# Weighted sums of a graph attention layer: one-hots made on ScalarE, block words loaded four at a time, a wait placed at the addition

**Trace summary.** One profiled execution on the slowest core, in us unless ns is written; L12 is line 12 of the kernel. 1 busy time (PEld: TensorE's weight loads), 2 busy tenths in 40 slices (PEclk: granted clock), 3 DMA queues, 4 the chain that ended last, 5 costly groups with the idle time before them and its releaser, 6 DMA issues. The chain is left out here.

```text
span 6521.2 us, 160966 instructions
## 1 busy us (share of the span) xinstructions
PE 4857.5 (74%) x45499; PEld 3781.0 (58%) x45500; DVE 4858.6 (75%) x11101; ACT 2086.6 (32%) x6090; POOL 4225.5 (65%) x4249
## 2 busy tenths in 40 slices
PE   5666667388888888888888667776676677777775
PEld 3444445277777777777777556644444464444444
DVE  5777775589888988889888754567777756666665
ACT  1001002166666666666666400211000111001001
POOL 5777774177777777777777245267777727777771
PEclk8888888699999999999999899988888887777777
DMA  3333332133333333333333166222222212222221
GB/s 108 92 92 91 93 91 62 47 91 94 91 92 91 89 92 91 92 90 90 91 92 91 43 170 184 69 73 72 72 72 72 73 39 70 69 69 69 69 69 36
DMA packets 401393, 545.13 MB, mean 84 GB/s; under 512 B 144934, under 2 KB 283318, under 8 KB 401180
## 3 DMA queue, kind: packets, MB, share of 16 engines
q0 software_dynamic: 193920, 331.22, 20.9%
q1 hardware_dynamic: 207388, 212.84, 11.6%
HBM read 464.79 MB, written 78.90 MB: 83 GB/s over the span
## 5 line engine op out<-in xcount | busy, mean ns | idle before, releaser
L797 POOL DMA_INDIRECT e_rows<-tab,e_idx x2424 | 2291.1, 945 | 813.9 <-issue 697.4
L1066 POOL DMA_INDIRECT acc<-tabx,a_idx x1616 | 1686.2, 1043 | 871.7 <-issue 468.0
L842 PE MATMUL e_wps<-e_w,e_hidT 64*128 64x192 f32 (+1 forms) x4848 | 792.4, 461 | 876.8 <-DVE e_hidT L913 874.1
L842 PEld LDWEIGHTS e_wps<-e_w,e_hidT 64*128 64x128 f32 x4848 | 539.6, 250 | 1080.9 <-DVE e_hidT L913 967.8
L827 PE MATMUL e_win<-e_feat,e_ohy 128*32 128x96 f32 (+1 forms) x19392 | 1027.7, 330 | 22.1 <-DVE e_feat L907 19.5
L827 PEld LDWEIGHTS e_win<-e_feat,e_ohy 128*32 128x32 f32 x19392 | 707.3, 131 | 452.2 <-issue 301.2
L898 DVE TENSOR_TENSOR e_feat<-e_wps,e_rows 128x256 f32<-128x256 f32 x606 | 257.5, 425 | 833.3 <-DMA e_rows<-tab,e_idx 763.3
L907 DVE TENSOR_TENSOR e_feat<-e_wps,e_rows 128x384 f32<-128x384 f32 (+1 forms) x1616 | 720.4, 498 | 0.0
L1129 PE MATMUL a_c<-acc,a_buffer 128*128 128x64 f32 (+1 forms) x4848 | 625.4, 272 | 121.6 <-ACT a_buffer L1107 121.6
L1129 PEld LDWEIGHTS a_c<-acc,a_buffer 128*128 128x128 f32 (+1 forms) x4848 | 590.9, 192 | 143.7 <-issue 143.7
L816 ACT ACTIVATE e_idx<-src 128x4 int32 (+1 forms) x606 | 123.3, 204 | 1598.5 <-DMA e_rows<-tab,e_idx 1576.4
(11 more groups left out here) (251 smaller groups left out, 7828.0 us busy)
## 6 DMA issues: line engine op xcount, KB each, us to landing
h_d<-a_buffer SPq DMA_DIRECT2D x202, 322.0 KB
s_hin<-h_d SPq DMA_DIRECT2D x202, 322.0 KB, 3.1
e_rows<-tab,e_idx POOLq DMA_INDIRECT x2424
e_ein<-in_e64T SPq DMA_DIRECT2D x202, 128.0 KB
acc<-tabx,a_idx POOLq DMA_INDIRECT x1616
a_ein<-in_e_h SPq DMA_DIRECT2D x202, 64.0 KB
e_ein<-in_e16T SPq DMA_DIRECT2D x202, 32.0 KB
tab<-p_rows SPq DMA_DIRECT2D x36, 160.0 KB
```

Of the source, the lines that this page charges most:

```text
L797: pool.indirect_dma_start(out=rows[:, s, t, :], out_offset=None, in_=k.tab0, in_offset=bass.IndirectOffsetOnAxis(ap=idx[:, s, t:t + 1], ax ...
L842: mm = pe.matmul(wps[:, e, 2 * u + j, 0:WC], hidT[half, edges], w2[half, :], start=True, stop=True)
L1066: pool.indirect_dma_start(out=rows[:, b, q, :], out_offset=None, in_=table, in_offset=bass.IndirectOffsetOnAxis(ap=idx[:, b, end, q:q + 1] ...
```

**Starting point.**

| what | value |
|---|---|
| time, median of 3 runs | 6518.27 us (6517.92 to 6519.3) |
| profiled execution: time, span | 6522.98 us, 6521.2 us |
| granted TensorE clock, mean | 0.885 |
| busy share PE, DVE, ACT, POOL | 74%, 75%, 32%, 65% |
| first `ohx` begins, last one begins | 3766.6 us, 4130.0 us |
| stage of the sums, 202 groups | about 363 us, 1.80 us for each group |

**Computes.**

```python
agg = jax.ops.segment_sum(alpha * h, dst, num_segments=n)   # alpha: one weight for each of 4 heads
out = node + jnp.concatenate([agg_s @ Wps, ...], axis=-1)
```

**Patch.** On ScalarE each of the eight tiles of a pair gets |key - iota| (one activation with a per-partition bias, read from `key_all` at an address that depends on the loop), and one more activation over the eight makes relu(1 - |key - iota|), which is the one-hot. ScalarE waits for the first eight before that last one. VectorE makes no one-hots for the groups any more. Its block words are loaded once for four groups, with the shift and the mask still in every group. Its wait for its own addition before is a plain wait, with no increment behind it. GpSimd and TensorE run what they ran.

```diff
@@ -181,7 +181,7 @@
                 sp.wait_ge(reduced, 12)
                 sp.dma_start(k.ctl_d.rearrange("(p j) c -> p j c", p=P), ctl[:, :, :]).then_inc(stored, 16)
                 sp.wait_ge(stored, 16)
-                sp.dma_start(k.ctl[0:1, :, :], k.ctl_d[0:k.G, :].unsqueeze(0)).then_inc(reread, 16)
+                sp.dma_start(k.ctl[0:1, :, :], k.ctl_d[0:k.G + 2, :].unsqueeze(0)).then_inc(reread, 16)
                 sp.dma_start(first_all[:, :, :], k.ctl_d[0:k.G, :].unsqueeze(0).to_broadcast([P, k.G, 5])).then_inc(reread, 16)
                 sp.wait_ge(reread, 32)
 
@@ -707,6 +707,14 @@
     eng.reg_alu(regs[0], regs[0], 255, ALU.bitwise_and)
     return (eng.snap(regs[0], min_val=0, max_val=k.NBLK - 2),
             eng.snap(regs[1], min_val=0, max_val=k.NBLK))
+
+
+def unpacked_blocks(eng, k, word, more):
+
+    eng.reg_alu(more, word, 8, ALU.logical_shift_right)
+    eng.reg_alu(word, word, 255, ALU.bitwise_and)
+    return (eng.snap(word, min_val=0, max_val=k.NBLK - 2),
+            eng.snap(more, min_val=0, max_val=k.NBLK))
 
 
 def block_address(eng, k, reg, value):
@@ -1573,8 +1581,9 @@
         ohx = sb("s_ohx", [P, U, TPG, H, NB])
         rel, key, off, mod = (sb("s_" + part, [P, TPG]) for part in ("rel", "key", "off", "mod"))
         win = ps("s_win", [P, U, 512])
+        apart = sb("s_apart", [P, 2, 2 * TPG, NB])
         h_in = [sem(f"s_h_in{s}") for s in range(R)]
-        cleared = sem("s_cleared")
+        cleared, apart_ready = sem("s_cleared"), sem("s_apart_ready")
         oh_ready, ohx_ready, win_ready, added = sem("s_oh_ready"), sem("s_ohx_ready"), sem("s_win_ready"), sem("s_added")
         ahead_in = sem("s_ahead_in")
         group_done = sem("s_group_done")
@@ -1614,6 +1623,24 @@
             def _(act):
                 act.activation(k.acc_all[:, half:k.NBLK * W], k.ones[:, 0:1].to_broadcast([P, k.NBLK * W - half]), ACT.Copy,
                                scale=0.0).then_inc(cleared, 1)
+
+                def ones_at(first, half, pair):
+                    for j in range(2 * TPG):
+                        ins = act.activation(apart[:, half, j, :], k.iota[:, :], ACT.Abs, scale=-1.0,
+                                             bias=k.key_all[:, bass.ds(first * TPG + j, 1)])
+                    ins.then_inc(apart_ready, 1)
+                    hold(act, k, apart_ready, pair + 1)
+                    act.activation(oh[:, half, :, :, :].rearrange("p u t n -> p (u t) n"), apart[:, half, :, :], ACT.Relu, scale=-1.0,
+                                   bias=k.ones[:, 0:1]).then_inc(oh_ready, 1)
+
+                def step(g, s, i):
+                    if s % 2 == 0:
+                        if not isinstance(g, int) or g >= U:
+                            hold(act, k, ohx_ready, g - 2)
+                            hold(act, k, oh_ready, i * 2 + s // 2 - 1)
+                        ones_at(g, s // 2, i * 2 + s // 2)
+
+                rounds(act, n, step, lo=U, U=U)
 
             @block.tensor
             def _(pe):
@@ -1642,16 +1669,10 @@
             @block.vector
             def _(v):
 
-                def ones_at(first, half):
-                    tiles = 2 * TPG
-                    v.tensor_tensor(oh[:, half, :, :, :].rearrange("p u t n -> p (u t) n"), over(k.iota[:, :], 1, tiles),
-                                    over(k.key_all[:, bass.ds(first * TPG, tiles)], 2, NB), ALU.is_equal).then_inc(oh_ready, 1)
-
-                ones_at(0, 0)
-                ones_at(2, 1)
                 v.memset(k.acc_all[:, 0:half], 0.0).then_inc(cleared, 1)
                 cur = v.alloc_register("s_block")
-                regs = registers(v, "s_dve")
+                words = [v.alloc_register(f"s_dve_word{u}") for u in range(U)]
+                more_reg = v.alloc_register("s_dve_more")
 
                 def link(ins):
                     ins.then_inc(more_link, 1)
@@ -1667,12 +1688,14 @@
                 def step(g, s, i):
                     if inside(g, n):
                         o, j = s, g
-                        block_, more = packed_blocks(v, k, j, regs)
+                        if s == 0:
+                            v.load(words, k.ctl[0:1, bass.ds(g, U), 4])
+                        block_, more = unpacked_blocks(v, k, words[s], more_reg)
                         if isinstance(g, int) and g == 0:
                             v.wait_ge(cleared, 2)
                         hold(v, k, win_ready, g + 1)
                         if not isinstance(g, int) or g >= 1:
-                            hold(v, k, added, g)
+                            v.wait_ge(added, g)
                         add(block_, o, j).then_inc(added, 1)
                         with v.If(more > 0):
                             hold(v, k, added, g + 1)
@@ -1693,9 +1716,6 @@
                                 link(add(at, o, j))
                             v.nop()
                         v.sem_inc(group_done)
-                        if s % 2 == 1 and inside(g + 3, n):
-                            hold(v, k, ohx_ready, g + 1)
-                            ones_at(g + 3, s // 2)
 
                 rounds(v, n, step, lo=U, U=U)
 
@@ -1724,7 +1744,7 @@
         k.rel, k.key_all = sb("rel", [P, T]), sb("key", [P, T + 4 * TPG])
         k.key = k.key_all[:, 0:T]
         k.lo, k.hi = sb("lo", [P, k.G]), sb("hi", [P, k.G])
-        k.ctl = sb("ctl", [1, k.G, 5], I32)
+        k.ctl = sb("ctl", [1, k.G + 2, 5], I32)
         k.attr, k.x = sb("attr", [P, k.NT]), sb("x", [P, k.NT, D])
         k.ident, k.iota, k.ones = sb("ident_sb", [P, P]), sb("iota_sb", [P, NB]), sb("ones", [P, P])
         keep = sb("keep", [P, max(k.NT * 192, T * H)])
```

**Outcome.** The kernel now needs 1.0% less time.

The changed kernel takes 6452.59 us (median of 4 runs, 6450.41 to 6454.53) against 6518.51 us for the kernel before, run beside it: a ratio of 0.9899, 95% interval 0.9882 to 0.9916, or 65.9 us less. The granted TensorE clock is 0.886 over the span, as before (0.885).

The account below looks back on a forecast made before the run. It took TensorE and ScalarE to bound a group at about 1.43 us instead of 1.80: 75 us less over 202 groups, about 5 us lost at the start, net about 70 us less, 6448 us, between 6425 and 6495.

Parts of the forecast that it names:

- VectorE sets the pace, and the gaps are its sequencer's.: Weighted-sums stage, before the change: VectorE, computing about half the time, sets the pace; 0.91 to 1.1 us gaps are its sequencer's.
- VectorE will need about 1.2 us a group.: VectorE after the change: 0.7 us an addition pair, gaps of 0.4 to 0.6 us, less than TensorE's 1.34.
- Bound by TensorE and ScalarE, 1.43 us a group.: Weighted-sums stage after the change: TensorE (2.67 us a pair) and ScalarE (2.3 to 2.7) bound a group at about 1.43 us.
- The saving, 202 x (1.80 - 1.43) = 75 us.: Weighted-sums stage: 202 groups fall from 1.80 to 1.43 us each, 75 us less before the loss at the start.
- ScalarE at 2.3 to 2.7 us a pair.: ScalarE's one-hots: eight 32-column activations 1.6 to 2.0 us, one of 256 columns 0.4, waits 0.3.
- the feared case of 0.4 us for each activation with an address from the loop: ScalarE: issuing loop-addressed biases costs 0.4 us or more, 3.9 us a pair, about 6553 us; chance of slower 0.06.
- The start.: Stage start: one-hots come behind ScalarE's clearing of half the sums, some 7 us, of which about 5 us show.

**Why the prediction was right, and which of its terms were off.**

The time fell by 65.9 us because VectorE's stream of instructions, which set the pace of the stage of the sums at 1.785 us a group, was shortened to 1.44 us a group: from the first addition to the last the stage went from 358.8 to 290.0 us. There it meets TensorE's own rhythm, 1.431 us a group, so that hardly more could be had. Kernels with one part of the change alone show the shares: four words in one load took 35.5 us off the stage, the one-hots on ScalarE 25.6 us, the plain wait 18.0 us. That adds up to 79.1 us, and 68.8 came.

- **"VectorE sets the pace, and the gaps are its sequencer's."** Right, and shown. In the kernel before, TensorE had finished a group 1.4 to 1.6 us before VectorE added it. With the one-hots on ScalarE and nothing else changed, gaps of 0.86 to 1.26 us stood before every addition and GpSimd waited for these additions. Where a group had no word to load, the gap was 0.47 us instead of 0.91. Without the increment behind the wait it was 0.77 instead of 0.86. The Trainium skill, Perfetto Trace Analysis, Sequencer Loop, says that an engine instruction is pushed into a queue and waits there, while control instructions execute in the sequencer itself; by that rule a wait that stands at the addition lets the sequencer go on. The 0.09 us a group agree with it, but would also be there if only the increment's own time were saved; no run here parts the two.
- **"VectorE will need about 1.2 us a group."** This term was wrong. The gaps were guessed at 0.4 to 0.6 us each; they are 0.33, 0.32, 0.45 and 1.94 us, because a load of four words costs not what one word costs but 0.45 us and some 0.22 us for each word more. VectorE's stream takes 5.76 us for four groups, 1.44 each. The step that failed is therefore that VectorE would be the quicker one by far. It is still the one that sets the pace, by 0.01 us a group.
- **"Bound by TensorE and ScalarE, 1.43 us a group."** The number holds (1.443 over the stage), in part by luck. The two bounds that were named, 1.34 us for TensorE and 1.15 to 1.35 for ScalarE, don't give 1.43; the 0.09 us on top had no term. The runs give it one: TensorE makes pauses of its own, 0.50 and 0.27 us in eight groups and some shorter ones, which make 1.431 us out of 1.34 and which neither eight buffers (stage 286.0 us) nor the lack of word loads on VectorE (286.7 us) removed. And VectorE's stream, mis-sized by 0.24 us, came out at the same value by chance. The granted clock in mid-stage is 1.00, full speed, before and after, so that TensorE's busier stream cost it no clock there.
- **The saving, 202 x (1.80 - 1.43) = 75 us.** Measured 68.8 us: the stage began from 1.785 us a group and ended at 1.443, a little less on both sides.
- **ScalarE at 2.3 to 2.7 us a pair.** Right at its lower end: 2.35 us from one batch of eight activations to the next where GpSimd doesn't hold it, 0.21 us from one activation of 32 columns to the next (0.307 us long each, overlapping) and 0.51 us for the one of 256. It has slack, 49.0 us of waiting for GpSimd, so the feared case of 0.4 us for each activation with an address from the loop did not come: the eight of them start 0.21 us apart.
- **The start.** Forecast 5 us of loss, since the one-hots come behind ScalarE's clearing. Measured 3.9 us: from the beginning of that clearing to the first addition it is 9.6 us before and 13.5 us after. 68.8 - 3.9 = 64.9 us, and the medians differ by 65.9.

That the parts don't add up has little to do with TensorE. Nearly all of the missing 10.3 us are between two parts, four words in one load and the plain wait: the wait gives 18.0 us where each group loads its own word (18.0 also with the one-hots on ScalarE), and 9.5 or 9.1 us where four are loaded at once, without or with the one-hots on ScalarE. It is in VectorE's own gaps, which sink by 0.37 us in four groups in the one case and by 0.18 in the other; the cause of it is open. The one-hots keep 23.8 of their 25.6 us. What TensorE's own pauses come from was not tried either: the longest, 0.50 us, stands once in its loop of eight groups and the 0.27 us two groups behind it, while it loads a word and branches in every group.

**What to carry to other kernels.**

An engine that is busy half of the time can still set the pace through what stands between its instructions: register loads, counted waits, address arithmetic. Read the gaps before each of its instructions round a whole pass of the loop, since a saving in three groups may come back in the fourth, and price each part by a kernel that has it alone and by one that lacks it alone: the wait was worth 18 us in the one and 9 in the other. When a row names an engine that was waited for, compare with the end of its work: the additions marked `<-PE s_win` came 1 us and more behind it. Before relieving an engine further, look at whether the next one already runs at its own rhythm: here 50 loads less on VectorE gave 3.3 us.

**What the runs showed of the hardware that was not expected.**

- Words loaded into registers have a price each: 0.45 us for the first and 0.20 to 0.22 us for each further one, by gaps with one, four and eight words (1.26, 1.91 to 1.94 and 2.72 us at the loop's edge, 0.47 without a load against 0.91 with one).
- An "issue" pause and a wait for another engine can be the same pause: 16.1 us put down to GpSimd in one kernel are 16.2 us of "issue" in the other, with nearly the same count (42 and 43) and the same longest one.
- HBM traffic in the stage rose from 185 to 227 GB/s (DMA share 0.68 to 0.76) and no wait of TensorE for `hin` appeared in mid-stage.
- A one-hot comparison of VectorE (two inputs in SBUF) that begins while GpSimd multiplies ends 0.28 us behind GpSimd's end, and takes up to 1.00 us instead of 0.42. In the kernel before none of the 102 is held up so (the longest takes 0.43 us), for GpSimd stands still while it waits for them; with four words at once alone 49 of 102 are, and the 102 take 61.8 us in all instead of 43.3. The additions, of which one input is in PSUM, keep their 0.38 us beside GpSimd. From that kernel:

```profile
3900.83 2.05 POOL L1593 TENSOR_TENSOR s_ohx<-s_oh,ex 128x512 f32<-128x512 f32 x2 [1.51 <-DVE s_oh L1656]
...
3902.35 0.81 DVE L1656 TENSOR_TENSOR s_oh<-iota_sb,key 128x256 f32<-128x256 f32 x1
```
